# Five output chunks a tile in a ring of four slots, where six were

## What was changed

A tile's products are cut into five chunks where they were cut into six: row pairs 0 to 1, 2 to 3, 4 to 5, 6 to 8 and 9 to 15, which are 118, 102, 86, 99 and 91 field pairs (a pair of a tile is 32 KB). The ring keeps four slots, and each is as large as the largest chunk, now 118 pairs where it was 110. With five chunks a tile the slots come round after four tiles and not after two, so the loops of the four compute engines run over four tiles (three rounds, between two tiles before and two behind), where they ran over two. The steps, their engines and the rest of the order stay.

```diff
-CHUNK_ENDS = [1, 3, 5, 7, 10, 16]
+CHUNK_ENDS = [2, 4, 6, 9, 16]
+PERIOD = 4
...
-        def slot(b, c):
-
-            return (CHUNKS * b + c) % OUT_RING
-
-        def wait_chunk_free(eng, r, b, c):
-
-            pr, pb = before(r, b)
+        def slot(u, c):
+
+            return (CHUNKS * u + c) % OUT_RING
+
+        def wait_chunk_free(eng, q, u, c):
+
+            pq, pu = before(q, u)
             if c >= OUT_RING:
-                eng.wait_ge(stored[b][c - OUT_RING], (r + 1) * 16)
-            elif not is_first(r, b):
-                eng.wait_ge(stored[pb][c + CHUNKS - OUT_RING], (pr + 1) * 16)
+                eng.wait_ge(stored[u % 2][c - OUT_RING], (tiles_of_parity(q, u) + 1) * 16)
+            elif not is_first(q, u):
+                eng.wait_ge(stored[pu % 2][c + CHUNKS - OUT_RING], (tiles_of_parity(pq, pu) + 1) * 16)
...
             super_tile(0, 0)
             super_tile(0, 1)
-            with pe.Fori(1, TILES // 2 - 1) as r:
-                super_tile(r, 0)
-                super_tile(r, 1)
-            super_tile(TILES // 2 - 1, 0)
-            super_tile(TILES // 2 - 1, 1, last=True)
+            with pe.Fori(0, TILES // PERIOD - 1) as q:
+                super_tile(q, 2)
+                super_tile(q, 3)
+                super_tile(q + 1, 0)
+                super_tile(q + 1, 1)
+            super_tile(TILES // PERIOD - 1, 2)
+            super_tile(TILES // PERIOD - 1, 3, last=True)
```

More of the change, by code:

```diff
@@ L93, in bilinear_interaction @@
     assert w.shape[0] == P and 2 * D == P and TILES % 2 == 0 and TILES >= 6
-    assert NS % UNITS == 0 and 2 * CHUNKS % OUT_RING == 0 and NG == 2
+    assert NS % UNITS == 0 and PERIOD * CHUNKS % OUT_RING == 0 and TILES % PERIOD == 0 and NG == 2
     assert all(chunks) and all(set(chunks[c]) - set(relief) for c in range(CHUNKS))
@@ L131, in bilinear_interaction @@
         block = ctx.enter_context(nc.Block())
[L133 to L146, removed]
-            return first + [(kind, n) for kind, n in later_order if not (last and kind == "v" and n == NG)]
@@ L149, in relieved_before, with is_first, before, following @@
-        def relieved_before(r, b, t):
-            return (2 * r + b) * NR + sum(n < t for n in relief)
-        def slot(b, c):
-            return (CHUNKS * b + c) % OUT_RING
-        def wait_chunk_free(eng, r, b, c):
-            pr, pb = before(r, b)
+        def is_first(q, u):
+            return isinstance(q, int) and q == 0 and u == 0
+        def before(q, u):
+            return (q, u - 1) if u > 0 else (q - 1, PERIOD - 1)
+        def following(q, u):
+            return (q, u + 1) if u < PERIOD - 1 else (q + 1, 0)
@@ new lines, in tiles_of_parity, with tile_and_group, order, relieved_before @@
+        def tiles_of_parity(q, u):
+            return PERIOD // 2 * q + u // 2
+        def tile_and_group(q, u, g):
+            return (q, u, g) if g < NG else (*following(q, u), g - NG)
+        def order(q, u, last):
+            first = [("v", 0)] if is_first(q, u) else []
+            return first + [(kind, n) for kind, n in later_order if not (last and kind == "v" and n == NG)]
+        def relieved_before(q, u, t):
+            return (PERIOD * q + u) * NR + sum(n < t for n in relief)
@@ L160, in wait_chunk_free @@
+        def slot(u, c):
+            return (CHUNKS * u + c) % OUT_RING
+        def wait_chunk_free(eng, q, u, c):
+            pq, pu = before(q, u)
             if c >= OUT_RING:
-                eng.wait_ge(stored[b][c - OUT_RING], (r + 1) * 16)
-            elif not is_first(r, b):
-                eng.wait_ge(stored[pb][c + CHUNKS - OUT_RING], (pr + 1) * 16)
-        def place(b, t, i, j):
+                eng.wait_ge(stored[u % 2][c - OUT_RING], (tiles_of_parity(q, u) + 1) * 16)
+            elif not is_first(q, u):
+                eng.wait_ge(stored[pu % 2][c + CHUNKS - OUT_RING], (tiles_of_parity(pq, pu) + 1) * 16)
@@ L166, in place, with product @@
+        def place(u, t, i, j):
             c = chunk_of[t]
             at = pair_of(i, j) - chunk_first[c]
[L168 to L174, removed]
+            return out_chunk[:, slot(u, c), cols(at, 1)]
+        def product(u, t, m, j, n):
+            return both_rows(place(u, t, 2 * m, j), n, F - 2 - 2 * m)
@@ L176, in load_w, with fields @@
+        def fields(u, j, n):
+            return v[u % 2][:, cols(j, n)].unsqueeze(1).to_broadcast([P, 2, n * D])
         def load_w(eng, k):
@@ L182, in _, with tile @@
         def _(sp):
-            def tile(r, b, last=False):
-                s = 2 * r + b
+            def tile(q, u, last=False):
+                s = PERIOD * q + u
                 for c, ts in enumerate(chunks):
-                    if c == (1 if is_first(r, b) else 0) and not last:
-                        sp.dma_start(v[1 - b][:, :], emb_rows[s + 1]).then_inc(v_loaded[1 - b], 16)
+                    if c == (1 if is_first(q, u) else 0) and not last:
+                        sp.dma_start(v[(u + 1) % 2][:, :], emb_rows[s + 1]).then_inc(v_loaded[(u + 1) % 2], 16)
                     sp.wait_ge(unit_read[max(t for t in ts if t not in relief)], s + 1)
                     if any(t in relief for t in ts):
-                        sp.wait_ge(relief_ready, relieved_before(r, b, ts[-1] + 1))
+                        sp.wait_ge(relief_ready, relieved_before(q, u, ts[-1] + 1))
                     sp.dma_start(out_rows[s, :, cols(chunk_first[c], chunk_pairs[c])],
-                                 out_chunk[:, slot(b, c), cols(0, chunk_pairs[c])]).then_inc(stored[b][c], 16)
+                                 out_chunk[:, slot(u, c), cols(0, chunk_pairs[c])]).then_inc(stored[u % 2][c], 16)
             sp.dma_start(v[0][:, cols(0, V_FIRST)], emb_rows[0][:, cols(0, V_FIRST)]).then_inc(v_first_loaded[0], 16)
@@ L202, in _ @@
             for s in range(TILES):
-                tile(s // 2, s % 2, last=s == TILES - 1)
+                tile(s // PERIOD, s % PERIOD, last=s == TILES - 1)
             for own in stored:
@@ L209, in _, with turn_group @@
         def _(pe):
-            def turn_group(r, b, g):
-                if is_first(r, b):
+            def turn_group(q, u, g):
+                if is_first(q, u):
                     pe.wait_ge(v_first_loaded[min(g, 1)], 16)
@@ L218, in turn_group, with project @@
                     bank, at = k * P // BANK, k * P % BANK
-                    last = pe.transpose(turned[:, bank, at:at + P], v[b][:, cols(2 * (g * TURNED + k), 2)], identity[:])
+                    last = pe.transpose(turned[:, bank, at:at + P], v[u % 2][:, cols(2 * (g * TURNED + k), 2)], identity[:])
                 last.then_inc(group_turned[g], 1)
-            def project(r, b, t, last_tile):
-                s = 2 * r + b
+            def project(q, u, t, last_tile):
+                s = PERIOD * q + u
                 if t == 0 or needs_group[t] > needs_group[t - 1]:
                     pe.wait_ge(group_kept[needs_group[t]], s + 1)
-                if is_first(r, b) and (t == 0 or needs_w[t] > needs_w[t - 1]):
+                if is_first(q, u) and (t == 0 or needs_w[t] > needs_w[t - 1]):
                     for k in range(needs_w[t - 1] + 1 if t > 0 else 0, needs_w[t] + 1):
@@ L230, in project @@
                     pe.wait_ge(unit_read[t - UNITS], s + 1)
-                elif not is_first(r, b):
+                elif not is_first(q, u):
                     pe.wait_ge(unit_read[t - UNITS + NS], s)
                 if turn_after.get(t) == NG and not last_tile:
-                    nr, nb = following(r, b)
-                    pe.wait_ge(v_loaded[nb], (nr + nb) * 16)
+                    nq, nu = following(q, u)
+                    pe.wait_ge(v_loaded[nu % 2], (tiles_of_parity(nq, nu) + nu % 2) * 16)
                 for m, j, n, at in steps[t]:
@@ L246, in project, with super_tile @@
                 last.then_inc(proj_ready[t], 1)
-            def super_tile(r, b, last=False):
-                for kind, n in order(r, b, last):
+            def super_tile(q, u, last=False):
+                for kind, n in order(q, u, last):
                     if kind == "v":
-                        turn_group(*tile_and_group(r, b, n))
+                        turn_group(*tile_and_group(q, u, n))
                     else:
-                        project(r, b, n, last)
+                        project(q, u, n, last)
             pe.wait_ge(identity_ready, 1)
@@ L257, in _, with keep_group @@
             super_tile(0, 1)
-            with pe.Fori(1, TILES // 2 - 1) as r:
-                super_tile(r, 0)
-                super_tile(r, 1)
-            super_tile(TILES // 2 - 1, 0)
-            super_tile(TILES // 2 - 1, 1, last=True)
+            with pe.Fori(0, TILES // PERIOD - 1) as q:
[5 more added lines that the diff above has]
+            super_tile(TILES // PERIOD - 1, 3, last=True)
         @block.scalar
         def _(act):
-            def keep_group(r, b, g):
-                s = 2 * r + b
+            def keep_group(q, u, g):
+                s = PERIOD * q + u
```

(73 more changed lines are left out.)

## The computation

```python
PAIRS = np.array(list(combinations(range(NUM_FIELDS), 2)), dtype=np.int32)
v_i = feature_emb[:, PAIRS[:, 0], :]
v_j = feature_emb[:, PAIRS[:, 1], :]
proj = jnp.einsum('bpd,ped->bpe', v_i, W)
return proj * v_j
```

## Baseline

| What | before |
| --- | --- |
| Time, median of 3 runs | 687.01 us (686.86 to 687.67) |
| Time of the profiled execution | 684.94 us |
| Span in its trace | 683.1 us |
| PE, DVE, ACT, POOL busy | 80%, 65%, 26%, 49% of the span |
| Bytes moved | 285.13 MB, mean 417 GB/s |
| Packets | 19,101, of which 2,128 under 512 B |
| DMA queue of loads and stores | 98.6% of 16 engines' span |
| The chain that ended last | DMA 64%, PE 19%, POOL 6%, DVE 5% |

### Its profile

One profiled execution on the slowest core, in us unless ns is written; L12 is line 12 of the kernel. 1 busy time (PEld: TensorE's weight loads), 2 busy tenths in 40 slices (PEclk: granted clock), 3 DMA queues, 4 the chain that ended last, 5 costly groups with the idle time before them and its releaser, 6 DMA issues.

```text
span 683.1 us, 7354 instructions
## 1 busy us (share of the span) xinstructions
PE 546.3 (80%) x2784; PEld 288.2 (42%) x2784; DVE 445.1 (65%) x720; ACT 180.3 (26%) x193; POOL 337.0 (49%) x166
## 2 busy tenths in 40 slices
PE   6968879888896988878787796977868787887860
PEld 3543435445453544434344343433434444444430
DVE  2858568676666757577676675857577676675860
ACT  2312413232241322413232231322413223131310
POOL 1735727345372645727345362645726346363640
PEclk9989999999998999999999999999999999999985
DMA  8999999999999999999999999999999999999994
GB/s 330 409 432 424 441 425 434 430 422 430 428 426 433 424 429 421 438 427 426 432 429 424 421 434 431 424 432 424 432 416 428 427 415 428 400 431 430 393 428 190
DMA packets 19101, 285.13 MB, mean 417 GB/s; under 512 B 2128, under 2 KB 2128, under 8 KB 4880
## 3 DMA queue, kind: packets, MB, share of 16 engines
q1 hardware_dynamic: 19088, 284.96, 98.6%
HBM read 24.90 MB, written 260.05 MB: 417 GB/s over the span
## 4 chain that ended last, share of the span: by engine, by line
DMA 64%; PE 19%; POOL 6%; DVE 5%; ACT 2%; issue 1%; DVEq 0%; POOLq 0%; SPq 0%; ACTq 0%
DMA out_dram<-out_chunk 63%; PE proj L243 17%; POOL out_chunk L309 6%; DVE out_chunk L344 4%; ACT out_chunk L280 2%; PE turned L219 2%; DVE out_chunk L341 1%; DMA v<-emb_dram 1%; ACT s_turned L272 0%; DVEq L105 0%; POOLq L319 0%; SPq L191 0%; ACTq L278 0%; DVEq L337 0%; DVEq L351 0%
## 5 line engine op out<-in xcount | busy, mean ns | idle before, releaser
L243 PE MATMUL proj<-w_turned,s_turned 64*128 64x448 f32 (+4 forms) x2528 | 514.8, 540 | 111.5 <-DVE out_chunk L344 109.7
L309 POOL TENSOR_TENSOR out_chunk<-out_chunk,v 128x896 f32<-128x896 f32 (+2 forms) x160 | 336.3, 2112 | 319.8 <-ACT out_chunk L280 319.8
L344 DVE TENSOR_TENSOR out_chunk<-proj,v 128x896 f32<-128x896 f32 (+5 forms) x464 | 418.8, 926 | 44.1 <-PE proj L243 43.1
L243 PEld LDWEIGHTS proj<-w_turned,s_turned 64*128 64x128 f32 x2528 | 260.1, 196 | 349.5 <-DVE out_chunk L344 229.3
L280 ACT COPY out_chunk<-proj 128x896 f32<-128x896 f32 (+2 forms) x160 | 146.6, 916 | 414.0 <-PE proj L243 223.7
L341 DVE TENSOR_TENSOR out_chunk<-proj,v 128x64 f32<-128x64 f32 x256 | 56.1, 219 | 175.0 <-DMA out_dram<-out_chunk 140.6
L272 ACT COPY s_turned<-turned 128x1024 f32<-128x1024 f32 x32 | 32.4, 1012 | 60.1 <-PE turned L219 60.1
L219 PE MATMUL turned<-identity,v 128*128 128x128 f32 x256 | 35.8, 284 | 5.1 <-DMA v<-emb_dram 5.1
L219 PEld LDWEIGHTS turned<-identity,v 128*128 128x128 f32 x256 | 28.1, 143 | 25.1 <-issue 25.1
L272 ACT ACT_TABLE_LOAD x1 | 1.3, 1283 | 0.7 <-PEq L361 0.7
L301 POOL TENSOR_SCALAR_AFFINE_SELECT identity<-identity 128x128 f32<-128x128 f32 x1 | 0.3, 292 | 0.2 <-POOL identity L299 0.2
## 6 DMA issues: line engine op xcount, KB each, us to landing
out_dram<-out_chunk SPq DMA_DIRECT2D x16, 3520.0 KB, 20.9
out_dram<-out_chunk SPq DMA_DIRECT2D x16, 3008.0 KB, 19.9
out_dram<-out_chunk SPq DMA_DIRECT2D x16, 2784.0 KB, 20.7
out_dram<-out_chunk SPq DMA_DIRECT2D x16, 2496.0 KB, 21.6
out_dram<-out_chunk SPq DMA_DIRECT2D x16, 2112.0 KB, 19.5
out_dram<-out_chunk SPq DMA_DIRECT2D x16, 1952.0 KB, 21.6
v<-emb_dram SPq DMA_DIRECT2D x15, 1024.0 KB, 21.4
w_turned<-w_dram SPq DMA_DIRECT2D x11, 512.0 KB, 11.5
```

The lines of the kernel that those rows point to most:

```text
L243: last = pe.matmul(proj[:, t % UNITS, half, cols(at + skip, n - skip)], s_turned[rows, m // TURNED, m % TURNED, :], w_turned[rows, cols(w_ ...
L309: nc.gpsimd.tensor_tensor(product(b, t, m, j, n), product(b, t, m, j, n), fields(b, j, n), ALU.mult).then_inc(relief_ready, 1)
L344: last = nc.vector.tensor_tensor(product(b, t, m, j + lead, n - lead), proj[:, t % UNITS, :, cols(at + lead, n - lead)], fields(b, j + lea ...
```

## On the chip

Change in run time: -0.21%.

| What | before | after |
| --- | --- | --- |
| Time, median of 20 runs each | 687.01 us (685.84 to 688.99) | 685.86 us (684.69 to 687.26) |
| Ratio, with 95% interval | | 0.9979 (0.9971 to 0.9987) |
| Span in the trace | 683.1 us | 684.3 us |
| Packets | 19,101 | 16,802 |
| Bytes moved | 285.13 MB | 285.20 MB |

The kernel is faster by 0.21%, and the interval leaves out 1. A second series gave 685.20 against 687.30 us, 0.9973 (0.9963 to 0.9983). The difference is smaller than what single executions differ by, and the two traced executions stand the other way round: 684.94 us before, 686.15 us after. So no duration of one trace less a duration of the other may be read as the gain; only what a trace shows of a mechanism may.

What follows compares the result with a forecast made beforehand. The prediction took the transfers, not an engine, to bound the kernel: 687.0 us less 1.4 (about 1.1 for sixteen stores saved, 0.3 for the lagging engine) is 685.6 us, with a range of 682.8 to 688.2 us.

Steps and rivals of the forecast that it cites:

- the sum: Whole kernel: 687.0 us less 1.4 us is 685.6 us, from sixteen stores saved and 0.3 us for the lagging engine.
- The transfers bound the kernel, and the bytes stay the same.: From 400 to 485 us: DMA share 1.00 at 429 GB/s, PE and DVE partly idle; sixteen of 96 stores go.
- A store less is worth 0.07 us, so sixteen are worth 1.1 us.: All stores: 0.07 us fixed cost a transfer, from a line through 512 KB weight pieces and 2,645 KB stores; an estimate.
- One engine of sixteen lags and sets the end.: At the end: share 0.06 from 675 to 680 us, rate 414 from 612 to 655 us; that engine always has work.
- The 0.3 us that I added: At the end: allowance for the lagging engine, whose gain is up to 3 us if its lag is partly per transfer.
- Quicker refilling is worth nothing, as the queue doesn't run dry.: Near the end: slot freed at 657.88 us, chunk issued about 6.5 us later, three chunks still queued; worth nothing by itself.
- The first store comes near 19.4 us and costs nothing.: At the start: first store carries 118 pairs, not 61; weights fill the queue until about 25 us, so nothing is counted.

## Afterwards

### Why the prediction held, and where its steps missed

The forecast was 685.6 us, and the time was 685.86 us. The main cause is that sixteen of the 96 stores went: with only these put back, the gain was gone. That the sum came so close is in part luck, as it added 0.3 us that nothing bears out, and put an even price on stores where the traces show a good part of the gain in one place.

*The transfers bound the kernel, and the bytes stay the same.* Right. The DMA engines were full at 429 GB/s before and 428 after in the middle of the run, while the matrix engine and the vector engine had idle time.

*A store less is worth 0.07 us, so sixteen are worth 1.1 us.* The cause was right, and the size was near. With the five chunks stored in 160 transfers in place of 80 the kernel took 690.31 us, 4.45 us more than with 80: 0.056 us a store, or 0.9 us for sixteen. With only the sixteen stores put back, in the same ring and the same loops, it took 686.55 us against 686.58 us for the kernel before: ratio 1.0002 (0.9988 to 1.0015), where the changed kernel had 0.9979 and 0.9973. Between these ratios lie 1.6 to 2.0 us, more than the price gives, though the intervals all but touch (the changed kernel's end at 0.9987 and 0.9983). A packet's usual time in the trace points the same way as the price: 582 ns for 15,616 bytes and 1,044 ns for 28,160, a line with about 7 ns at no bytes, and eight packets fewer a tile on each engine are 0.06 us. Whether it is the packet or the transfer that costs wasn't settled. But on the engine that lands last, an even saving at every store isn't seen. Between the fifth tile and the fourteenth it took 41.14 to 41.21 us a tile in five traces of six chunks, and 41.16 and 41.17 in two of the changed kernel. Over the last two tiles it took 79.9 us with six chunks and 79.1 with five, and 79.7 with five chunks and the sixteen stores put back. In that difference, 0.56 to 0.58 us is one stall (a gap of 0.3 us and a slow packet), found there in all six traces with 96 stores and in neither with 80. So the price of 0.056 us a store is an average; what sets the place of the stall stays open.

*One engine of sixteen lags and sets the end.* Right as to the engine: its landings fall behind those of the fifteenth, from 0.1 us in the second tile to 7.2 us in the last before the change, and from 1.1 to 8.2 us after, and at the end it works alone. But the fall of the rate to 414 GB/s from 612 to 655 us, taken as a sign of the lag, was another thing: most of it is one stretch from 635 to 640 us at 291 GB/s, in which other engines ran dry. In the Trainium skill, the page "DMA: Bandwidth & Descriptors", section "Latency and other measured facts", says that two of the sixteen engines are usually slower than the others. The traces here agree that an engine can be slower, and show one with this lag of 7.2 us; they don't number the engines. The 0.3 us that I added because a part of its lag might be paid by the transfer has nothing to show for it: the lag grew by 7.1 us over these tiles with 96 stores and with 80.

*Quicker refilling is worth nothing, as the queue doesn't run dry.* Too broad, though right for this change. In windows from 635 to 640 us the engines' share was 0.68 before and 0.98 after, so some did run dry with six chunks. The slowest did not: apart from the one gap of 0.3 us its packets follow each other over the last two tiles, and with the larger ring but the old number of stores nothing was gained. A shallower ring shows the limit of it: with three chunks in place of four the kernel took 702.50 us, 16.6 us more. The queue was not empty there; in a stretch with a load of fields it moved 249 GB/s in place of 421, with the engines closer in step (the first and the fifteenth landing 0.8 us apart in the thirteenth tile, in place of 3.8). That being closer in step is what slows the load wasn't tried by itself.

*The first store comes near 19.4 us and costs nothing.* It came at 20.67 us, and from 35 to 40 us the DMA share was 0.96, where it was 1.01 before. The engine that sets the end had finished its first tile at 69.7 us, against 69.8 us before, so nothing of it was left by then.

*What the sum left out.* The loops, and whether they matter isn't settled. Six chunks with the loops over four tiles took 686.50 and 686.47 us against 687.24 and 687.30 for the kernel before, some 0.7 to 0.8 us less, of which only the second series is clear of no difference (0.9976 to 0.9997). With no loops at all the margin was 0.69 us. But the kernel with five chunks and 96 stores has the loops over four tiles as well, took 686.55 us, and showed no margin to the kernel before (1.0002). So five chunks in place of six in the same loops account for 1.27 us where the two were timed side by side, 685.20 against 686.47 us, and the loops for something from nothing to 0.8 us, of which no way is known.

### What to carry to other kernels

Where the transfer queue is full from the first load to the last store, look for what makes a byte dear: in this kernel fewer and larger stores, of two or three megabytes, were worth some hundredths of a microsecond each on average. To price so small a thing, multiply it (80 stores more, not 16 fewer), then put back just the part in question, and look in the trace whether the price is paid evenly: here more than half a microsecond of it was one stall near the end. And don't call a ring deep enough because the queue never empties: with three chunks in place of four the kernel took 702.50 us in place of 685.86, the DMA engines drifted less far apart, and loads among stores were slower.

### What the runs showed of the hardware

A load among stores can cost far more than its bytes. With a chunk begun only when the store three chunks back had landed, the queue moved 249 GB/s in 5 us while a megabyte of fields was read, and 429 GB/s with stores alone; with four chunks it moved 421 GB/s beside such a load.

Storing the two halves of the partitions one after the other is dear: the kernel took 1.0998 times as long (1.0950 to 1.1046), though bytes and data packets were the same; cutting the same stores by columns cost 0.6% over the changed kernel (690.31 over 685.86). The page "DMA: Bandwidth & Descriptors" of the Trainium skill, section "Rules for kernel authors", advises against two transfers to disjoint halves of the partitions, because they share the same engines and serialize. This kernel agrees with the advice, and shows a loss beyond that: packets of 23,296 bytes went from 874 to 1,015 ns on average, as 13% of them took over 1.5 us where 0.5% had. (The trace with 1,015 ns is of an execution with a span of 765.1 us, longer than those behind the ratio.)

The slowest engine ran at the others' speed once the compute engines had stopped. Late in the changed kernel its packets of 25,344 bytes took 962 to 982 ns in the tile before the last, where the others' median was 940 ns, and 940 to 944 ns in the last tile, from 669 us on. What disturbs it while they run wasn't tried.
